# The order of the first microseconds: first chunk of x ahead of the weights, halving of the experts' weights behind the first trig products

## What was changed

Six things are moved or added. The first chunk of x is requested by itself, ahead of the constants, and the other three chunks of the first sequence behind the weights of the projections; VectorE's waits for these loads are put where the data are first used. On TensorE, the transposition of the first chunk moves ahead of the weights' transpositions. On ScalarE, the first chunk's epsilon and the copy of its transposed rows move ahead of the copies of the weights. Of the three products of zeros ahead of the weights, one moves behind the weights' transpositions. One more product of zeros stands ahead of the first chunk's q and k transpositions. The halving of the experts' weights moves from ahead of the first trig products to behind them.

```diff
         @block.sync
         def _(sp):
+            sp.dma_start(x_sb[:, 0:1, :], x_rows[0][:, 0:1, :]).then_inc(x0_in, 16)
             sp.dma_start(cst[:, :], consts).then_inc(cst_in, 16)
-            sp.dma_start(x_sb[:, 0:NCH, :], x_rows[0]).then_inc(x0_in, 16)
...
             sp.dma_start(w_raw[:, 2, :], wq2).then_inc(w_in, 16)
+            sp.dma_start(x_sb[:, 1:NCH, :], x_rows[0][:, 1:NCH, :]).then_inc(x_rest_in, 16)
             sp.dma_start(w_vl[:, C:C + E], wg).then_inc(wg_in, 16)
...
             pe.wait_ge(zeros_ready, 1)
-            warm_up(bank[2], 3)
+            warm_up(bank[2], 2)
...
             pe.wait_ge(cst_in, 16)
+            transpose_x(first, 0)
             pe.wait_ge(w_in, 112)
             for i in range(6):
                 dst = bank[i // 4][:, (i % 4) * C:(i % 4 + 1) * C]
                 pe.transpose(dst, w_raw[:, i, :], ident).then_inc(wT_mm, 1)
+            warm_up(bank[2], 1)
             pe.wait_ge(wT_ready, 3)
...
             def transposes(at, c):
+                if is_peeled(at, 0, 1):
+                    warm_up(bank[2], 1)
...
             for i, w in enumerate((wk2, wv, wout)):
                 act.dma_start(w_raw[:, 3 + i, :], w).then_inc(w_in, 16)
...
+            add_eps(first, 0)
+            copy_xT(first, 0)
+
             act.wait_ge(wT_mm, 4)
             nc.scalar.copy(w_qk[:, :], bank[0][:, :]).then_inc(wT_ready, 1)
...
             def moments(at, c):
+                if is_peeled(at, 0, 1):
+                    dve.wait_ge(x0_in, 16)
+                if is_peeled(at, 1, 2):
+                    dve.wait_ge(x_rest_in, 16)
...
-            dve.wait_ge(x0_in, 16)
-            dve.wait_ge(cst_in, 16)
...
                 run(variance, at, c, 3)
+                run(trig_1, at, c, 0)
+                run(trig_0, at, c, 0)
                 if is_peeled(after(at, 0), 0, 1):
                     halve_experts()
-                run(trig_1, at, c, 0)
-                run(trig_0, at, c, 0)
```

More of the change, by code:

```diff
@@ L149, in attention_moe_kernel @@
         cst_in, w_in, wg_in, we_in = sem("cst_in"), sem("w_in"), sem("wg_in"), sem("we_in")
-        x0_in, x_in = sem("x0_in"), sem("x_in")
+        x0_in, x_rest_in, x_in = sem("x0_in"), sem("x_rest_in"), sem("x_in")
         wT_mm, wT_ready, we_half = sem("wT_mm"), sem("wT_ready"), sem("we_half")
@@ L276, in transpose_x, with first @@
                 pe.transpose(p_tt[:, 2 * P:3 * P], xn[c % 2][:, :], ident).then_inc(x_mm, 1)
+            def first(k, m=1):
+                return k
+            pe.wait_ge(cst_in, 16)
+            transpose_x(first, 0)
+            pe.wait_ge(w_in, 112)
+            for i in range(6):
+                dst = bank[i // 4][:, (i % 4) * C:(i % 4 + 1) * C]
+                pe.transpose(dst, w_raw[:, i, :], ident).then_inc(wT_mm, 1)
+            warm_up(bank[2], 1)
+            pe.wait_ge(wT_ready, 3)
             def times_weights(at, c, dst, i, cols, weights):
@@ L478, in step @@
                     scores_and_states(after(at, 1), (c + 1) % NCH, 0)
-                run(transpose_x, at, c, 3)
+                if not is_peeled(after(at, 3), 0, 1):
+                    run(transpose_x, at, c, 3)
                 run(values, at, c, 2)
@@ L497, in _, with add_eps, copy_xT, first @@
                 act.dma_start(w_raw[:, 3 + i, :], w).then_inc(w_in, 16)
+            def add_eps(at, c):
+                act.wait_ge(mean_var_ok, at(1))
+                if not is_peeled(at, 0, 2):
+                    act.wait_ge(rstd_ready, at(-1))
+                nc.scalar.activation(vare[c % 2][:, :], mean_var[c % 4][:, 1:2], ACT.Copy,
+                                     bias=EPS).then_inc(vare_ready, 1)
+            def copy_xT(at, c):
+                act.wait_ge(x_mm, at(1))
+                nc.scalar.copy(xnT[c % 4][:, :].rearrange("p (r t) -> p r t", r=2),
+                               p_tt[:, 2 * P:3 * P].unsqueeze(1).to_broadcast([P, 2, P])).then_inc(xnT_ready, 1)
+            def first(k, m=1):
+                return k
+            add_eps(first, 0)
+            copy_xT(first, 0)
             act.wait_ge(wT_mm, 4)
@@ L506, in _ @@
             nc.scalar.mul(w_vl[:, C + E:C + 2 * E], w_vl[:, C:C + E], -1.0).then_inc(wT_ready, 1)
[L508 to L515, removed]
             def copy_w_hi(i):
@@ L520, in copy_w_hi @@
                 nc.scalar.copy(w_hi[:, i, :], w_bits[:, i, :].bitcast(F32)).then_inc(w_hi_ready, 1)
[L522 to L527, removed]
             def copy_hi(at, c):
@@ L606, in step @@
                 run(gates, at, c, 0)
-                run(add_eps, at, c, 3)
+                if not is_peeled(after(at, 3), 0, 1):
+                    run(add_eps, at, c, 3)
                 run(values, at, c, 1)
-                run(copy_xT, at, c, 2)
+                if not is_peeled(after(at, 2), 0, 1):
+                    run(copy_xT, at, c, 2)
                 run(weigh_0, at, c, 0)
@@ L750, in trig_0 @@
             def trig_0(at, c):
+                if is_peeled(at, 0, 1):
+                    dve.wait_ge(cst_in, 16)
                 dve.wait_ge(qk_mm, at(1))
```

## The computation

```python
xn = (x - mean) / sqrt(var + 1e-5)
q1, k1, q2, k2, v = (xn @ W.T for W in (Wq1, Wk1, Wq2, Wk2, Wv))   # 16 heads of 8
q1, k1, q2, k2 = rotary(q1), rotary(k1), rotary(q2), rotary(k2)
pattern = where(causal, (q1 @ k1.T) / 8 * (q2 @ k2.T) / 8, 0)
s = (pattern @ v) @ Wout.T
gate = softmax(xn @ Wg); two largest kept, weights scaled to sum 1
f = sum of the two kept (xn @ We[e]) * weight
out = x + s * silu(f)
```

## Baseline

| | before |
|---|---|
| time, median of 3 runs | 261.06 us (260.87 to 263.38) |
| the profiled execution's own time | 262.68 us |
| its span in the profile | 260.9 us |
| TensorE matmul busy | 244.7 us (94%) |
| VectorE busy | 231.9 us (89%) |
| GpSimd busy | 219.0 us (84%) |
| ScalarE busy | 214.2 us (82%) |
| share of TensorE in the chain that ended last | 87% |

### Profiler output for the unedited kernel

How to read it: one execution, slowest core, us unless ns; L and a number is a source line. 1 busy time by engine, 2 the same in 40 slices (tenths; PEclk the granted TensorE clock), 3 DMA queues, 4 the chain that set the end, 5 groups by cost and what they waited for, 6 DMA issues and landing times.

```text
span 260.9 us, 11728 instructions
## 1 busy us (share of the span) xinstructions
PE 244.7 (94%) x4288; PEld 167.1 (64%) x4288; DVE 231.9 (89%) x736; ACT 214.2 (82%) x900; POOL 219.0 (84%) x373
## 2 busy tenths in 40 slices
PE   8379999999999999999999999999999999998882
PEld 3134665666777776666677777667767777765551
DVE  2396999999999999989999999999999999997662
ACT  1366888989989998998989998989989998997831
POOL 1699798789999899889989999889988999887321
PEclk9995999999999999999999999999999999999997
DMA  5900000000000000000000000000000000000000
GB/s 137 337 15 0 5 4 3 3 14 14 13 13 13 14 15 13 3 14 14 13 13 13 14 15 13 13 4 14 15 10 13 15 14 13 13 14 13 14 23 20
DMA packets 11095, 6.03 MB, mean 23 GB/s; under 512 B 928, under 2 KB 11040, under 8 KB 11040
## 3 DMA queue, kind: packets, MB, share of 16 engines
q1 hardware_dynamic: 10608, 5.09, 6.9%
q10 hardware_dynamic: 432, 0.20, 0.3%
HBM read 3.19 MB, written 2.10 MB: 20 GB/s over the span
## 4 chain that ended last, share of the span: by engine, by line
PE 87%; issue 6%; DVE 2%; ACT 2%; POOL 1%; DMA 1%; POOLq 0%; ACTq 0%
PE bank L382 13%; PE bank L446 13%; PE bank L463 10%; PE bank L287 10%; PE bank L289 7%; PE bank L288 7%; PE bank L371 7%; PE bank L282 5%; PE bank L276 3%; PE bank L309 3%; PE bank L473 2%; PE bank L322 2%; PE bank L257 2%; PE bank L356 1%; PE bank L355 1%
## 5 line engine op out<-in xcount | busy, mean ns | idle before, releaser
L543 ACT ACTIVATE wF<-bank,exp_chosen 128x128 f32<-128x128 f32 x256 | 81.8, 498 | 20.8 <-PE bank L289 16.9
L645 POOL TENSOR_TENSOR kv<-rot,vl 128x1024 f32<-128x1024 f32 x32 | 62.5, 1953 | 0.1
L861 DVE TENSOR_TENSOR qZ<-bank,rot 128x512 f32<-128x512 f32 x64 | 41.2, 686 | 5.9 <-PE bank L446 5.2
L746 DVE TENSOR_TENSOR trig<-bank,cst 128x512 f32<-128x512 f32 (+2 forms) x96 | 42.4, 496 | 3.8 <-PE bank L282 3.8
L382 PE MATMUL bank<-q2Th,k2T 32*64 32x256 f32 x512 | 43.5, 399 | 0.6 <-PE bank L396 0.3
L841 DVE TENSOR_TENSOR s2m<-bank,cst 128x512 f32<-128x512 f32 x64 | 43.0, 672 | 0.0
L446 PEld LDWEIGHTS bank<-kv,s2m 64*64 64x64 f32 x2048 | 33.2, 134 | 15.2 <-issue 15.2
L287 PE MATMUL bank<-w_hi,xnT_hi 128*128 128x512 f32 (+1 forms) x84 | 39.9, 475 | 0.0
L446 PE MATMUL bank<-kv,s2m 64*64 64x64 f32 x2048 | 38.2, 221 | 1.5 <-issue 1.4
L817 DVE TENSOR_REDUCE f<-wF 128x128 f32<-128x1024 f32 x32 | 38.7, 1208 | 0.1
L580 ACT ACTIVATE q2Th<-bank,cst 128x128 f32<-128x128 f32 x128 | 36.9, 386 | 0.0
(11 more groups left out here) (79 smaller groups left out, 551.8 us busy)
## 6 DMA issues: line engine op xcount, KB each, us to landing
x_sb<-in_L_attn_x SPq DMA_DIRECT2D x8, 256.0 KB, 4.5
out<-res SPq DMA_DIRECT2D x32, 64.0 KB, 1.5
w_e<-in_L_ffn_We SPq DMA_DIRECT2D x1, 512.0 KB, 4.5
cst<-shape_consts SPq DMA_DIRECT2D x1, 166.5 KB, 2.7
w_raw<-in_L_attn_Wk ACTq DMA_DIRECT2D x1, 64.0 KB, 2.8
w_raw<-in_L_attn_Wv ACTq DMA_DIRECT2D x1, 64.0 KB, 3.1
w_raw<-in_L_attn_Wq SPq DMA_DIRECT2D x2, 32.0 KB, 2.9
w_raw<-in_L_attn_Wout ACTq DMA_DIRECT2D x1, 64.0 KB, 3.1
```

The lines of the kernel that those rows point to most:

```text
L543: mul = nc.scalar.activation(wF[c % 2][:, :, e], p_f[:, (e - half * EB) * C:(e - half * EB + 1) * C], ACT.Copy, scale=exp_chosen[c % 2][:, ...
L645: nc.gpsimd.tensor_tensor(kv[c % 4][:, :].rearrange("p (h d i) -> p h d i", h=H, d=D), k1.unsqueeze(2).to_broadcast([P, H, D, D]), v.unsqu ...
L746: return nc.vector.tensor_tensor(trig[:, :, cols].rearrange("p s (n i) -> p s n i", i=D), qk.unsqueeze(1).to_broadcast([P, 2, n, D]), tab. ...
L861: nc.vector.tensor_tensor(qZ[c % 2][:, half * BANK:(half + 1) * BANK].rearrange("p (s d i) -> p s d i", d=D, i=D), p_z[half][:, :].rearran ...
```

## On the chip

The edit saved 1.0% of the run time.

The changed kernel takes 259.31 us (median of 20 runs), the kernel before 262.51 us in 20 runs beside it. The ratio is 0.9898, with a 95% interval from 0.9875 to 0.9921: 2.7 us are gained (2.1 to 3.3). The two medians lie 3.2 us apart, and the two profiled executions 3.7; gains are given here by the ratio, since it has the interval. The span of the profiled execution falls from 260.9 to 257.2 us.

A forecast was written before the change was run, and what follows sets the result against it. TensorE was taken to bound the kernel, busy nearly all the time and waiting at the start. The projection's 2.3 us less 0.84 us for the halving left about 1.5 us of gain, forecast 259.5 us, range 256.6 to 261.8 us.

The forecast's parts named there:

- The 1% that divided the chances: Whole time: faster by over 1% had chance 0.30, within 1% 0.59, slower by over 1% 0.11.
- The front: Kernel start: the first projection needs only the weights and starts at about 7.9 us, 2.3 earlier.
- The halving: VectorE, behind the first trig products: 0.84 us stands ahead of the first chunk's gate and is given back.
- The clock: Fall to 0.50 from 19 us stays, shifted; if the wait before it were filled, up to 2.8 us less.
- The slower side: Start: clock never rises to full, first projections and experts take twice 3.5 us, time near 263; slower by over 1% 0.11.

## Looking back

### Why the prediction was right, and where it was not

**The main cause.** The gain comes from the order of ScalarE's and TensorE's programs at the start: the first chunk's epsilon, transposition and copy no longer stand behind the weights. With this order alone, loads as before, the ratio was 0.9913 (0.9883 to 0.9943), and with the loads moved as well 0.9879 (0.9837 to 0.9921); the whole change has 0.9898 (0.9875 to 0.9921). With the loads alone it was 1.0032 (0.9978 to 1.0087). With the whole change except its two later products of zeros (matmuls of zeros, which only keep TensorE busy) it was 0.9869 (0.9827 to 0.991). No run moved the order of one of the two engines without the other. In the trace of the kernel before it is ScalarE's that counts: TensorE had transposed the weights by 6.84 us and then waited 2.58 us for the normalised chunk, whose epsilon ScalarE added only at 7.57.

**The time came out closer than its parts.** The forecast of 259.5 us was 261.06, the median of three runs of the kernel before, less the 1.5 us of gain. Twenty runs gave 262.51, so the start of the sum was 1.45 us too low, while the gain of 2.7 us (2.1 to 3.3) was 1.2 above the forecast. The two errors cancel, and that the forecast lies within 0.2 us of the measured 259.31 is in part luck. The 1% that divided the chances lies inside the interval: the ratio is 1.02% below 1, on the side that had the chance 0.30 and not 0.59.

**The front, as forecast.** The prediction put the first projection (TensorE's first product of x with the weights of q and k) at 7.9 us, 2.3 earlier, because only the weights would be left to wait for. It started at 7.66 instead of 10.18, right behind ScalarE's last copy of the weights. The two later products of zeros fell into waits, also as forecast: they run at 6.59 and 9.59 us, and each ends by the time at which what TensorE waits for next is there. That two products ahead of the weights are left and not three helped the front: in the runs that kept three, with the first chunk moved, the projection started at 8.56 and 8.79, and yet the time gained was no less by their intervals.

**The halving.** The prediction took the 0.84 us of the halving (one multiplication of the experts' weights on VectorE) off the gain, since it now stands in VectorE's chain, and had 1.5 us left at the choice of experts. The trace agrees in size: the lead over the kernel before is 2.45 us at the trig products (q and k times the rotary table, ahead of the halving), 1.61 at the mask of the weights' bits behind it, and 1.78 at kv (GpSimd's product of k and v) and at the end of the choice of experts. The path was another one at its end: the last step of the choice of experts, exp_chosen on VectorE, ended in both kernels within 0.02 us of kv, so by these ends it was GpSimd's work, which runs on from the mask to kv, that set the 18.31 us of the kernel before. As a price of the time the halving was not seen: with the halving moved alone, the trace shows 0.7 us more from the trig products to kv, and the time did not rise (0.999, interval 0.9964 to 1.0016). And it is not a price of the new place alone: with the chunk moved and the halving left ahead, as soon as the experts' weights landed (9.45 us), the mask started at 11.52, against 11.20 in the whole change.

**The clock: the step that failed.** The prediction said of TensorE's fall to the lower clock: "I take this fall to stay, shifted." It did not stay at its length. In the two profiles the stretch at granted clock 0.50 fell from 6.8 to 3.4 us, and the part of it in which TensorE worked from 6.0 to 3.4. In it the lead grew from 1.78 us, at kv, to 3.05, at the first products of masked scores with kv. The prediction had priced a shorter stretch at up to 2.8 us of time, if the new order filled the wait before the fall. About half of that, 1.3 us, came, and without the condition: TensorE's two waits there, for kv and for ScalarE's experts' results, were 0.94 and 0.76 us before and are 0.94 and 0.75 after. Why the stretch was shorter stays open. So the forecast gain of about 1.5 us was short, and 2.7 us (2.1 to 3.3) was measured.

How much of the 2.7 is clock over all runs is known only roughly, as the fall comes at another place in each run. The four profiles of kernels with the first chunk moved have one stretch at half clock of 3.4 us each. The four others have 6.8 us (the kernel before, and the loads alone), 10.2 (the halving alone) or two of 3.4 (the products of zeros alone). The place counts beside the length: with the loads alone the 6.8 us lie from 11.1 to 18.0, partly over a wait of TensorE of 1.25 us, and the first masked products start 1.4 us earlier than in the kernel before, of which the first projection explains 0.3.

Of the 38 runs of the kernel before beside the experiments, 21 have a mean granted clock of 0.973 to 0.977 with a median of 263.9 us, and 17 have 0.980 to 0.990 with 262.2. With the first chunk moved, in whatever company, none of 42 runs is below 0.981. The one profile at hand of a run as low, with the halving moved alone and a mean of 0.976, is the one with 10.2 us at half clock. The gain has two parts then. With the chunk's move alone, 260.05 us stands against 262.3 for those 10 of the 23 runs of the kernel before beside it that lie in the higher group, a gain of 2.3 us, of which 1.27 stands in its own trace at kv; the rest of the 3.2 us between the medians is the low group, which has gone. That it has gone because TensorE no longer waits 2.6 us for the first chunk is argued, not shown. Nor does the mean clock alone settle a time. The products of zeros alone also left no run of 12 below 0.980, four even at 0.997 or above; these four took 262.1 to 262.8 us, no less than the kernel before in its higher group, and the ratio was 0.9965 (0.9935 to 0.9995), about a third of the whole change's gain.

The Trainium skill, "TensorE: Matmul & The Clock Gate", in "Part 1: The HAM clock gate (the "warmup" mystery)", says that the lower clock is the default and that sustained activity releases it. The traces agree: both returns, at 21.7 us after the change and at 25.8 before, come in stretches in which TensorE is busy without a break. The Trainium skill says in the same section that the cold part at a kernel's start varies from run to run. The traces agree here too: the three products of zeros ahead of the weights took 4.32, 4.82 or 5.49 us in the five profiles that have three.

**The slower side**, half clock for the first projections, did not come: the profile after has granted clock 1.00 there, and the first long projection takes 0.97 us as before. A fall soon behind them can come and cost little: without the two later products of zeros, the profile has the clock at half from 10.6 to 14.0 us, over the second chunk's projections (1.81 us for the long one, against 0.97), and that kernel still took 259.5 us.

### What to carry to other kernels

At the start of a kernel, read on every engine what stands ahead of the first tile in that engine's own program: a small operation behind bulk work that it doesn't need (here 0.2 us of epsilon behind the weights' copies) holds up the whole first tile, and requesting its data earlier gained nothing while the order stood (ratio 1.0032). Price the order and the clock apart: the stretch at half clock was shorter as well (3.4 us against 6.8 in two profiles), and it moves from run to run in place and length, so compare many runs and their mean clocks, not two traces. A sum starts from the time before: take it from many runs too, as three of them were 1.45 us off here. And where a chain names a load or a small operation, look at what ended together with it on another engine.

### What the runs showed of the hardware that was not expected

The small product exp_chosen (128x8, two inputs in SBUF) on VectorE took 1.21 us in the kernel before and 0.61 in the changed one, and in both ended within 0.02 us of kv on GpSimd, which had started first. In the six other profiles it ended within 0.03 us of kv, wherever it started (0.7 to 1.3 us behind kv's start). One step later, in the kernel before, with GpSimd idle from 26.5 to 28.2 us, it took 0.16 us at 26.59. The Trainium skill, "SBUF — State Buffer", section "Who interferes with whom", says that a VectorE instruction with two inputs in SBUF contends with a GpSimd instruction that reads SBUF, that the lock on the ports they share is exclusive, and that the order of issue decides who is blocked. These ends agree with that.

The granted clock fell without a long idle stretch: in the profile after, at 18.3 us, TensorE had been busy 0.43 us of the microsecond from 16 and 0.25 of the one from 17, and was busy in the instant of the fall. The profiles of the kernels differ in when it falls (from 10.6 to 21.7 us) and in how long it stays low (3.4, 6.8 or 10.2 us), and yet behind the start they all take nearly the same time: from the first products of masked scores with kv to the end it is 232.2 us after (257.2 - 25.05), 232.8 before, 232.6 with the chunk's move alone, and at most 233.4 in the eight profiles.

The column of the granted clock reads 1.00 from the first windows of every profile, but the three products of zeros ahead of the weights took 5.49 us in three profiles, 4.82 in the kernel before and 4.32 with the loads alone. One such product takes 1.02 us later at 1.00 and 1.88 at 0.50. So the first products ran as if at half clock, for a time that differs between the profiles, and the weights' transpositions behind them moved by up to 1.2 us; an earlier or later first projection in a single trace must be read with that.
